# A transformer layer in pairs: three steps moved to ScalarE, context loaded transposed, no loop, new work lists

## What was changed

- Normalisation of x and of x1: VectorE's `tensor_scalar` becomes an activation of ScalarE, x times rstd plus a column. VectorE makes minus the mean, GpSimd multiplies it with rstd.
- The copy of transposed a out of PSUM moves from VectorE to ScalarE.
- The mask: before, ScalarE copied the scores e out of PSUM plus u, VectorE inverted the mask and filled the masked places. Now ScalarE writes the fill minus u, and VectorE copies the scores from PSUM where the mask is set (the masked logits shift with u, which the softmax of a row does not see).
- The context arrives with its columns on partitions, and its transposes on TensorE and their copies on ScalarE are gone. Wo arrives transposed.
- No loop: all steps are written out. The small copies into `carrier` are gone.
- The weights' work is cut into functions, called at steps 1 to 7; the weights have tiles of their own. All lists, lags and the order of banks are new.

```diff
-FILLS = [("snT", 4, 0), ("trd", 7, 2), ("trc", 4, 1), ("G", 5, 3), ("wo", 4, 1), ("trx", 1, 3),
-         ("mT1", 3, 0), ("e", 5, 2), ("ffn", 7, 0), ("V", 2, 2), ("U", 4, 1), ("pv1", 3, 3),
-         ("pv0", 3, 2), ("aT", 5, 0), ("q", 1, 1), ("mT0", 2, 2), ("trx2", 4, 3), ("ot0", 3, 0),
-         ("ot1", 3, 2), ("au", 5, 1), ("kv", 1, 3)]
+FILLS = [("trd", 12, 0), ("e", 10, 3), ("U", 9, 2), ("pv0", 8, 3), ("pv1", 8, 1), ("ffn", 12, 0),
+         ("ot0", 8, 3), ("mT0", 7, 2), ("ot1", 8, 1), ("aT", 10, 1), ("snT", 8, 3), ("q", 6, 2),
+         ("V", 7, 0), ("trx2", 9, 2), ("kv", 6, 0), ("au", 10, 1), ("wo", 8, 3), ("mT1", 7, 0),
+         ("G", 9, 2), ("trx", 5, 1)]
...
-def steps(eng, emit):
-    for t in range(FIRST):
-        emit(Step(t, t))
-    with eng.Fori(0, (LAST - FIRST) // UNROLL) as i:
-        for j in range(UNROLL):
-            emit(Step(i * UNROLL + (FIRST + j), FIRST + j))
-    for t in range(LAST, UNITS + LAGS - 1):
-        emit(Step(t, t))
+def steps(emit):
+    for t in range(UNITS + LAGS - 1):
+        emit(Step(t, t))
...
-                    sp.dma_start(cx[:, v.mod % 2, :, :], ctx_u[v.n]).then_inc(cx_in[v.mod % 2], 16)
+                    at_least(sp, done["e"], v.n - 3)
+                    at_least(sp, done["U"], v.n - 3)
+                    sp.dma_start(ctxT[:, v.mod, :, :, :], ctx_d[v.n]).then_inc(cx_in[v.mod], 16)
...
# TensorE
             def step(t):
+                transpose_grid(t.back(12))
+                scores(t.back(8), 1)
+                if t.n == 7: turn_weights()
+                if t.n == 6: make_N()
+                if t.n == 7: make_y_sum()
+                cross_scores(t.back(10))
+                cross_values(t.back(9))
+                scores_for_max(t.back(7), 0)
+                weighted_values(t.back(8), 0)
+                weighted_values(t.back(8), 1)
+                linear_layer(t.back(12), 0)
+                transpose_out(t.back(8), 0)
+                transpose_max(t.back(7), 0)
+                if t.n == 5: make_M()
+                transpose_out(t.back(8), 1)
+                linear_layer(t.back(12), 1)
+                scores(t.back(7), 0)
+                transpose_a(t.back(10))
+                transpose_s(t.back(8))
+                queries(t.back(6))
+                transpose_v(t.back(7))
+                scores_for_max(t.back(7), 1)
+                transpose_x2(t.back(9))
+                keys_values(t.back(6))
+                cross_output(t.back(10))
+                output_layer(t.back(8))
+                transpose_max(t.back(7), 1)
+                cross_queries(t.back(9))
+                if t.n == 6: make_sums()
+                transpose_x(t.back(5))
...
# ScalarE
             def take_cross_scores(v):
                 if v.live():
                     r = v.mod % 2
-                    act.wait_ge(done["e"], v.n + 1)
                     act.wait_ge(u_done, v.n + 1)
                     at_least(act, a_done, v.n - 1)
                     for b in range(PAIR):
-                        last = nc.scalar.activation(em[:, r, b, :], bank("e")[:, b * P:(b + 1) * P],
+                        last = nc.scalar.activation(em[:, r, b, :], fill[:, b * P:(b + 1) * P],
                                                     ACT.Identity, bias=u[:, r, b:b + 1])
-                    last.then_inc(out["e"], 1)
+                    last.then_inc(filled_done, 1)
+            def take_a(v):
+                if v.live():
+                    act.wait_ge(done["aT"], v.n + 1)
+                    at_least(act, done["au"], v.n - 1)
+                    copy(aT[:, v.mod % 2, :, :],
+                         bank("aT")[:, 0:256].rearrange("p (b n) -> p b n", b=PAIR)).then_inc(out["aT"], 1)
+            def normalise(n, v, src, to):
+                r = v.mod % 2
+                act.wait_ge(shift_done[n], v.n + 1)
+                for b in range(PAIR):
+                    last = nc.scalar.activation(to[:, b, :], src[:, b, :], ACT.Identity,
+                                                bias=shift_col[:, n, r, b:b + 1], scale=rstd[:, n, r, b:b + 1])
+                last.then_inc(xn_done[n], 1)
...
             def step(t):
+                take_x(t.back(1))
+                normalise_x(t)
+                normalise_x1(t.back(4))
+                take_cross_values(t.back(4))
+                take_values(t.back(3), 0)
+                take_values(t.back(3), 1)
+                take_max(t.back(2), 0)
+                cross_exps(t.back(5))
+                exps(t.back(2), 0)
+                take_a(t.back(5))
+                take_s(t.back(3))
+                take_v(t.back(2))
+                take_keys_values(t.back(1))
+                take_x2(t.back(4))
+                if t.n == 1: take_weights()
+                take_max(t.back(2), 1)
+                take_cross_queries(t.back(4))
+                take_grid(t.back(6))
+                take_cross_scores(t.back(4))
+                exps(t.back(2), 1)
...
# VectorE
-                carry_wait(n)
...
+                if n in (0, 1):
+                    at_least(dve, shift_done[n], v.n - 1)
+                    V_.tensor_scalar(minus[:, n, r, :], mv[:, n, r, :, 0], -1.0, None, ALU.mult)\
+                        .then_inc(minus_done[n], 1)
...
             def fill_masked(v):
...
-                    V_.copy_predicated(em[:, r, :, :], masked[:, r, :].rearrange("p (b t) -> p b t", b=PAIR),
-                                       fill[:].rearrange("p (b t) -> p b t", b=PAIR))\
-                        .then_inc(where_done, 1)
+                    V_.copy_predicated(em[:, r, :, :], mask[:, r, :].rearrange("p (b t) -> p b t", b=PAIR),
+                                       bank("e")[:, 0:256].rearrange("p (b t) -> p b t", b=PAIR))\
+                        .then_inc(out["e"], 1)
...
# GpSimd
+            def shift(v, n):
+                if v.live():
+                    r = v.mod % 2
+                    pool.wait_ge(rstd_done[n], v.n + 1)
+                    at_least(pool, xn_done[n], v.n - 1)
+                    pool.wait_ge(minus_done[n], v.n + 1)
+                    G_.tensor_tensor(shift_col[:, n, r, :], minus[:, n, r, :], rstd[:, n, r, :],
+                                     ALU.mult).then_inc(shift_done[n], 1)
```

More of the change, by code:

```diff
@@ L187, in decoder_layer @@
         y = sb("y", [2, PAIR, D])
[L191 to L210, removed]
+        place = sb("place", [2 * XC * D])
+        Wq, Wk = (place[:, k * XC * D:(k + 1) * XC * D].rearrange("p (j n) -> p j n", j=XC) for k in range(2))
+        prob = place[:].rearrange("p (b g v c q) -> p b g v c q", b=PAIR, g=GROUPS, v=2, c=2)
+        Wv, WoT = (sb(n, [XC, D]) for n in ("Wv", "WoT"))
+        u_part, G_part, y_part = (sb(n, [D]) for n in ("u_part", "G_part", "y_part"))
+        ones = sb("ones", [P])
+        u_0_part = sb("u_0_part", [1])
+        b_prod = sb("b_prod", [XC])
+        GT = sb("GT", [2, KC, PAIR, P])
+        U, x1, x1b, x2, xn2, xn3 = (sb(n, [2, PAIR, D]) for n in ("U", "x1", "x1b", "x2", "xn2", "xn3"))
         ps_s = stack.enter_context(nc.psum_tensor("ps_s", [P, GROUPS, 512], F32))
@@ L221, in decoder_layer @@
         xr_in = [sem(f"xr_in{r}") for r in range(4)]
-        cx_in = [sem(f"cx_in{r}") for r in range(2)]
+        cx_in = [sem(f"cx_in{r}") for r in range(4)]
         mask_in = [sem(f"mask_in{r}") for r in range(2)]
@@ L238, in decoder_layer @@
         rstd_done = [sem(f"rstd_done{i}") for i in range(3)]
+        minus_done = [sem(f"minus_done{i}") for i in range(3)]
+        shift_done = [sem(f"shift_done{i}") for i in range(3)]
         xn_done = [sem(f"xn_done{i}") for i in range(3)]
@@ L330, in step @@
             def step(t):
-                store_y(t.back(9))
-                v = t
-                if v.live() and not (isinstance(v.n, int) and v.n < 2):
+                store_y(t.back(12))
+                v = t.back(2)
+                if 3 <= v.n < UNITS:
                     load_x(v)
[L335 to L339, removed]
+                copy_k(t.back(6))
+                load_residual(t.back(7))
+                load_context(t.back(7))
+                load_mask(t.back(8))
+            steps(step)
             for r in range(2):
@@ L346, in _, with product_of_weights, make_M, make_N @@
             mm, tr = nc.tensor.matmul, nc.tensor.transpose
[L348 to L359, removed]
+            def product_of_weights(to, a, w):
                 for c in range(KC):
                     for j in range(XC):
[L362 to L374, removed]
+                        last = mm(to[:, c * D:(c + 1) * D], a[:, j, c * P:(c + 1) * P], w[:, j, :],
+                                  start=(j == 0), stop=(j == XC - 1))
+                return last
+            def make_M():
+                pe.wait_ge(score_in, 16 * 2)
+                product_of_weights(ps_s[:, 0, :], Wq, Wk).then_inc(M_made, 1)
+            def make_N():
+                pe.wait_ge(value_in, 16 * 2)
+                product_of_weights(ps_s[:, 2, :], Wv, WoT).then_inc(N_made, 1)
```

(196 more changed lines are left out.)

277 lines of the change are left out of this document (100 added, 177 removed).

## What the kernel has to compute

```python
x = x + attn(layernorm(x))                      # x: (64, 128, 256)
x = x + xattn(layernorm(x), ctx, ctx, mask)     # ctx: (64, 128, 256), mask: (64, 128, 128)
x = x + ffn(layernorm(x))

def attn(x):                                    # 16 heads of 16, 4 key/value heads
    x_norm = x * rsqrt(mean(x * x) + eps) * g
    q, k, v = x_norm @ w_q, x_norm @ w_k, x_norm @ w_v
    q, k = q * rope, k * rope
    s = softmax(q @ k.T / 16) @ v
    return s + s @ w_o

def xattn(q, k, v, mask):                       # width 1024, one head
    Q, K, V = q @ Wq.T + bq, k @ Wk.T + bk, v @ Wv.T + bv
    e = where(mask == 0, -2**15, Q @ K.T / 32)
    return softmax(e) @ V @ Wo.T + bo

def ffn(x):                                     # x and weight rounded to an fp6 grid in blocks of 32
    return dequant(quant(x)) @ dequant(quant(weight)).T + bias
```

## Baseline

| | before |
|---|---|
| median of 3 executions | 787.31 us (787.21 to 791.23) |
| the profiled execution's own time | 789.07 us |
| its span | 787.3 us |
| TensorE (PE) busy | 723.4 us, 92% |
| TensorE weight load (PEld) busy | 583.1 us, 74% |
| VectorE (DVE) busy | 709.6 us, 90% |
| ScalarE (ACT) busy | 379.6 us, 48% |
| GpSimd (POOL) busy | 220.7 us, 28% |
| chain that ended last | DVE 46%, PE 32%, issue 17%, DMA 2% |

### Profiler output for the unedited kernel

How to read it: one execution, slowest core, us unless ns; L and a number is a source line. 1 busy time by engine, 2 the same in 40 slices (tenths; PEclk the granted TensorE clock), 3 DMA queues, 4 the chain that set the end, 5 groups by cost and what they waited for, 6 DMA issues and landing times.

```text
span 787.3 us, 18880 instructions
## 1 busy us (share of the span) xinstructions
PE 723.4 (92%) x6686; PEld 583.1 (74%) x6686; DVE 709.6 (90%) x1859; ACT 379.6 (48%) x713; POOL 220.7 (28%) x256
## 2 busy tenths in 40 slices
PE   2867999999999999899998999899998999999974
PEld 2654777787878877688777877778786878887763
DVE  2755889999999999899998999989998999999894
ACT  1023455555555555455553555445553555555531
POOL 1100123223333322323332233222331332333342
PEclk9969999999999999999999999999999999999997
DMA  8211221122221211122221122122211211111001
GB/s 298 83 47 52 57 56 54 55 69 69 68 61 53 64 52 58 57 68 68 68 69 41 49 63 68 57 68 69 57 54 43 68 56 53 55 42 48 15 14 41
DMA packets 49381, 48.96 MB, mean 62 GB/s; under 512 B 4480, under 2 KB 46464, under 8 KB 48896
## 3 DMA queue, kind: packets, MB, share of 16 engines
q1 hardware_dynamic: 49280, 47.61, 20.5%
HBM read 35.01 MB, written 8.39 MB: 55 GB/s over the span
## 4 chain that ended last, share of the span: by engine, by line
DVE 46%; PE 32%; issue 17%; DMA 2%; ACT 1%; SPq 1%; DVEq 0%; POOL 0%; POOLq 0%; ACTq 0%
DVE stats L899 5%; DVE top L979 5%; PE ps_s L504 4%; PE ps_f L425 4%; PE ps_f L432 4%; PE ps_s L523 3%; PE ps_f L433 3%; PE ps_f L435 3%; DVE place_c L916 3%; DVE place_b L1089 3%; PE ps_f L418 3%; PE ps_f L540 3%; DVE u_prod L1025 3%; DVE em L1049 2%; DVE scale L814 2%
## 5 line engine op out<-in xcount | busy, mean ns | idle before, releaser
L735 ACT ACTIVATE place_a<-ps_s 128x2048 f32<-128x2048 f32 x64 | 120.3, 1879 | 100.9 <-PE ps_s L526 100.9
L979 DVE TENSOR_REDUCE top<-ps_s 128x16 f32<-128x2048 f32 x64 | 145.7, 2277 | 15.4 <-PE ps_s L504 14.6
L1205 POOL TENSOR_TENSOR rstd<-var,minus_half 128x2 f32<-128x2 f32 x96 | 66.1, 698 | 94.8 <-DVE var L909 74.6
L1222 POOL TENSOR_TENSOR place_c<-place_c,y_bias 128x512 f32<-128x512 f32 x32 | 40.7, 1272 | 160.3 <-DVE place_c L1003 160.3
L523 PE MATMUL ps_s<-qT,kT 32*128 32x256 f32 x1024 | 80.8, 400 | 1.4 <-ACT topT L653 1.4
L504 PE MATMUL ps_s<-kT,qT 32*128 32x256 f32 x1024 | 76.1, 412 | 5.4 <-ACT place_a L735 3.6
L1231 POOL TENSOR_TENSOR x2b<-place_b,f_bias 128x512 f32<-128x512 f32 x32 | 40.7, 1271 | 116.6 <-DVE place_b L1089 116.6
L653 ACT ACTIVATE topT<-ps_f 128x256 fp32r<-128x256 f32 x64 | 24.6, 384 | 92.3 <-PE ps_f L514 92.3
L504 PEld LDWEIGHTS ps_s<-kT,qT 32*128 32x128 f32 x1024 | 47.9, 190 | 23.6 <-issue 17.6
L540 PE MATMUL ps_f<-place_a,V 128*32 128x512 f32 x512 | 63.2, 612 | 0.0
L526 PE MATMUL ps_s<-topT,sel 32*128 32x256 f32 x512 | 61.9, 462 | 0.0
(11 more groups left out here) (150 smaller groups left out, 1968.3 us busy)
## 6 DMA issues: line engine op xcount, KB each, us to landing
x<-in_x SPq DMA_DIRECT2D x32, 256.0 KB, 2.9
xr<-in_x SPq DMA_DIRECT2D x32, 256.0 KB, 2.9
cx<-in_ctx SPq DMA_DIRECT2D x32, 256.0 KB, 2.7
out<-y SPq DMA_DIRECT2D x32, 256.0 KB, 2.2
kT<-kT SPq DMA_DIRECT2D x32, 128.0 KB, 2.2
mask<-in_mask_BxSxS_ik SPq DMA_DIRECT2D x32, 128.0 KB, 2.9
place_b<-in_L_xattn_Wo SPq DMA_DIRECT2D x1, 1024.0 KB, 7.6
place_a<-in_L_xattn_Wq SPq DMA_DIRECT2D x1, 1024.0 KB, 8.4
```

The lines of the kernel that those rows point to most:

```text
L735: nc.scalar.activation(prob[:, b, :, :, :, :].rearrange("p g v c q -> p (g v c q)"), ps_s[:].rearrange("p g n -> p (g n)"), ACT.Exp, scale ...
L979: V_.tensor_reduce(heads, ps_s[:].rearrange("p g (c h k) -> p g c h k", c=2, h=2), AX_X, ALU.max).then_inc(max_done[b], 1)
L1205: G_.tensor_tensor(rstd[:, n, r, :], var[:, n, r, :], minus_half[:], ALU.pow)\
L1222: G_.tensor_tensor(x1b[:, r, :, :], x1[:, r, :, :], wide(y_bias[:].unsqueeze(1), [P, PAIR, D]), ALU.add)\
```

## Measured

Change in run time: -6.2%.

The changed kernel takes 742.17 us (median; 741.2 to 743.05) against 789.27 us (787.21 to 792.27) for the kernel before: a ratio of 0.938, 95% interval 0.933 to 0.944, or 47 us less.

The account below looks back on a forecast made before the run. The prediction took TensorE and VectorE as both full, with TensorE setting the pace after the change. Terms: 787 - 21 (context transposes) - 12 (loop) - 3 (Wo transposes) - 5 = 746 us, range 727 to 768.

Parts of the forecast that it names:

- Two full engines, both to be relieved: Mid-run, TensorE and VectorE both need about 21.5 of 22 us a pair; relieving one alone would give little.
- The loop, 12 us: TensorE's 9.2 us of issue before the transposes of s is the loop's jump back; removing it saves about 12 us.
- The context transposes, 21 us: TensorE loses four context transposes, 0.65 us a pair, saving 21 us over 32 pairs.
- VectorE falls to 19.5 us and no longer sets the pace; TensorE does: VectorE loses normalisations, copy of a and carriers, 2.6 us a pair, falling to about 19.5 us; TensorE then sets the pace.
- Start and end, 8 us, part of it given back by the depth: Wo's transposes save 3 us at the start, spread weight work a few more; extra steps at the end cost some back.
- The strongest way to be slower: ScalarE before transposes of x, x1 and cross output: 1 us waits at two TensorE places give about 800 us; slower 0.09.

## Looking back

### Why the prediction was right, and where its reasons failed

The forecast was 746 us, in a range of 727 to 768 us; 742.17 us were measured. The time was right. Of its reasons, three failed (the two full engines, the price of the context transposes, the fall of VectorE's load) and one term was mis-sized; that the sum came within 4 us is in part luck. In what follows a step is the time from one pair to the next, and the wall is the engine whose work sets that time.

**What makes the 47 us.** Kernels that each hold one part of the change more divide it. The kernel before takes 790.6 us. With its loop written out it takes 775.0 us. Without the small copies into `carrier` and the context transposes as well, it takes 771.3 us. With the new mask, lists, lags, order of banks and start (Wo transposed among it) as well, but the normalisations of x and x1 and the copy of a still on VectorE, it takes 739.1 us. With these three on ScalarE too, which is the changed kernel, it takes 742.2 us; the last two cannot be told apart. So the loop makes a third, and the main cause is the new lists together with the new mask and start, 32 us. The move to ScalarE brought nothing on top of them.

How those 32 us come about is read from the traces and was not tested part by part. VectorE was the wall, and part of its work was waiting for GpSimd. Between the kernels of 771.3 and 739.1 us four of its operations, three of which had lain under one of GpSimd's, became shorter: `scale` in front of the rounding fell from 858 to 175 ns, the copy under the mask from 911 to 447, the two products for u from a mean of 691 to 469 each. That is 1.59 us a step. The mask's inversion, 0.28 us, is gone too. The step fell from 21.58 to 20.69 us, where TensorE was busy 190 of 190 us.

That the old lists could not have done it is not shown. In the old lists, written out, the move to ScalarE alone took 760.7 us, 14.3 us less than without it. All the reductions of work together, the new mask among them, took 773.7 us in the one placement that was tried.

**Two full engines, both to be relieved.** This failed. The prediction read 185 of 190 us on both engines as two walls at about 21.5 us a pair. Only VectorE was one. With the context transposes alone taken away, in the kernel before written out, the time went from 775.0 to 773.5 us and the step stayed at 21.70 us. With the normalisations and the copy of a alone moved to ScalarE it went to 760.7 us, and the step from 21.69 to 21.19 us, where TensorE was busy 190 of 190 us and VectorE waited for it. TensorE's busy time had been stretched by VectorE's pace: with 0.65 us a pair of transposes gone it fell by only 0.13 us a pair.

**The loop, 12 us.** Right: the four gaps of 3.1 us before a step's first transposes were the jumps. 15.6 us were measured; the trace does not explain the difference.

**The context transposes, 21 us.** This term failed, for the same reason. It took the busy time of the four transposes, 0.65 us a pair, for time on the path, since TensorE was said to set the pace. Taken away alone they gave 1.5 us. In the changed kernel, four more transposes a pair cost 4.7 us and not 20. The step did fall by 0.63 us, from 21.69 to 21.06 us, and so the sum came out nearly right for another reason. Where VectorE does not hold TensorE up the transposes seem to count: TensorE was full at 21.19 us a step with them, in the old lists with the move alone, and at 20.69 us without them, in the new lists with the moved work put back. No run changed them alone there.

**VectorE falls to 19.5 us and no longer sets the pace; TensorE does.** This step failed as well, for VectorE. It counted the removed operations and took the others' durations as fixed. VectorE was busy 181 of 190 us after, about 20.1 us of a step of 21.06 us. In the new lists the rotation of the keys takes 1784 ns instead of 675 and a two-element operation 1067 ns instead of 221, because each starts just after a long operation of GpSimd and waits for its end: 1.95 us a step, more than the 1.45 us that the move saves (1.86 us moved, less two negations of 206 ns). With the work put back, the two waits vanished, VectorE's busy time stayed at 181 us, and the step fell to 20.69 us with TensorE full. The old lists had such waits too, about 1.65 us a step: 854 ns for `scale` against 174 after, 857 for the mask's fill against 433, and 0.95 us for the first product with u against 0.41. For TensorE the step was nearly right: it was busy 186.9 of 190 us after, and what idle time it had was waiting for VectorE's sum x1.

**Start and end, 8 us, part of it given back by the depth.** Mis-sized: the first pair's result came 6.5 us earlier than in the written-out kernel and the pipeline emptied in 10.2 us less. The added depth cost nothing that shows. Which part of the new start and lists gave this was not tried.

**The strongest way to be slower**, ScalarE's list between the moments and the transposes, was the wrong place to look. TensorE's waits for ScalarE sum to about 6 us in the whole execution after. What held the whole change up in the old lists, as the trace reads, was the bank of the cross scores, which VectorE frees later than ScalarE did: TensorE waited 11.1 us of 380 for it, and no engine was full.

**What stays open.** How the 32 us divide between fewer waits at GpSimd, the mask's fill straight from PSUM, the new order of banks and the new start was not tried part by part. Nor were the move to ScalarE and the context transposes together, with the old mask, in the old lists: by the 21.19 us at which TensorE was full there, this is the open rival to the new lists.

### What to carry to other kernels

Two engines at 98% busy need not be two walls: take some work from each alone, and see whose relief shortens the step. Before moving work off VectorE, look at its small operations that take several times their shortest duration; if they lie under GpSimd's, the order of the two engines can be worth as much as the work, as it was here. A move between engines and the lists that carry it are to be tried together: here the whole set gave 1 us beyond the loop in one placement in the old order and 33 us in the new one, while the move alone gave 14 us in the old order and nothing in the new.

### What the runs showed of the hardware

- A few hundredths of a microsecond decided which engine waits. Where VectorE's rotation of the keys started 0.05 us after a GpSimd addition, it took 1.78 us instead of 0.68. Where it started 0.02 us before that addition, GpSimd's took 1.80 us instead of 1.30 and the kernel was no slower.
- VectorE's masked copy with its data in SBUF started 0.5 us into a GpSimd operation of 1.05 us and took 0.86 us. With its data in PSUM it took 0.43 us, with the same GpSimd operation running from before its start to after its end.
- VectorE's four copies of one element a step, 143 ns each by the profile, were nearly free: without them the step was 0.12 us shorter.
- A jump back of the hardware loop kept TensorE idle for 3.1 us. Writing the steps out showed no cost: the kernel got 15.6 us shorter, and 0.90 MB went over the instruction queue q8 instead of 1.05.
